# Two blocks of FIR-filtered modulated convolution and feed-forward on eight cores: block 1's conv sums reach the head order by indirect DMAs instead of one-hot products

## The chip, the cores and the metric

One Trainium2 chip, eight cores. The batch of 128 is split, 16 samples to a core; no core talks to another. The metric is the device time in microseconds (us) of the slowest core, smaller is better. A core has TensorE (PE in the rows; PEld is its weight load), VectorE (DVE), ScalarE (ACT), GpSimd (POOL) and SyncE (SP), which only issues DMAs. ScalarE and GpSimd issue DMAs too, each on a queue of its own.

## The reference, cut to what matters

```python
# x: (128, 32, 512), cond_512: (128, 64)
def cond(x, style, weights, biases, mod_w, mod_b):     # 4 modulated, demodulated convs, kernel 3, 32 channels
    for i, typ in enumerate(('same', 'upsample', 'same', 'downsample')):
        x = _layer(x, style, weights[i], biases[i], mod_w[i], mod_b[i], typ)
    return x
def ffn0(x, w_gate_up, w_down):                        # 512 -> 2 x 1376 -> 512
    g = x @ w_gate_up.T
    return (silu(g[..., :1376]) * g[..., 1376:]) @ w_down.T
def ffn1(x, up, down, perm):                           # 16 heads of 32, 32 -> 128 -> 32
    t = x[:, perm].reshape(-1, 16, 32)
    t = gelu(einsum('bhd,hdm->bhm', t, up))
    t = einsum('bhm,hmd->bhd', t, down).reshape(-1, 512)
    return t[:, argsort(perm)]
x = x + ffn0(cond0(x))
x = x + ffn1(cond1(x))
```

The permutation mixes the 512 positions of a row, and each (sample, channel) pair is a row of its own.

## The kernel before, in words

A core holds 16 samples of 32 channels, 512 columns of tokens (TOK), as four groups (SUBS) of four samples. The four convs of a block are folded into one linear map per sample, with 12 taps over blocks of J = 4 positions. **Start** (to about 53 us on core 4): style products, a few products on zeros (`keep_warm`, L988, counts in WARM_UPS), the taps' three steps for both blocks (`step`, L532 to L549, and `step_end`, L565 and L567), block 0's conv. The first step takes the seed rows that VectorE writes (`first_matrix`, L505). **Block 0's feed-forward** (to 143.4 us) is 11 pieces of high/low split fp32r products (L886 to L888); its four output groups go to banks 4 to 7, and VectorE adds the residual (`add_residual`, L1307).

**Block 1**, where nearly all of the change lies, runs in this order:

- SyncE stores each group of the new residual `res` (`store_x1`, L924) and loads it back in the conv's layout (`load_blocks`, L932), part by part, in one queue.
- TensorE's order is written out by hand. It turns `res` with 128 x 128 transposes (`turn`, L1099, four groups of four), does the conv of sixteen samples (`convolve`, L814) and, between them as BETWEEN says, the four stages of the small network for the rows at both ends of a sample (`net_products`, L628), whose values VectorE computes (`net_values`, L716 to L770). A fifth stage turns them to rows (L650). ScalarE and VectorE split the rows into high and low parts (L784, L791), four each, and TensorE adds them to each group's bank (`add_edges`, L822).
- ScalarE copies the turned residual (L1225); SyncE stores it to `x_columns` (L944); GpSimd gathers its permuted rows into `picked` with four indirect DMAs (L975).
- ScalarE and VectorE split the conv sums into z_hi and z_lo (L834, L839), and TensorE brings them into the heads' order by one-hot matrices (`permute`, L1133, 40 products), which GpSimd made during the feed-forward (L971). VectorE copies each quarter (L1324).
- For each quarter q of four heads: `heads_up` (L1148), four products of 32 rows by 512 tokens, one in each bank of four; four Gelus on ScalarE (L1236); `heads_down` (L1159), four products into 32 partitions each; VectorE adds the picked residual (L1329); GpSimd scatters the quarter to the output (L980).

The order of the heads on TensorE before:

```python
permute(0); permute(1, [0]); heads_up(0); permute(1, [1]); permute(2); heads_up(1)
permute(3); heads_up(2); heads_down(0); heads_down(1); heads_up(3)
for n in range(2, len(sum_parts)): heads_down(n)
```

## Time and profile before

| | us |
|---|---|
| median of 3 runs | 189.36 (189.04 to 189.63) |
| the profiled execution's own time | 187.53 |
| its span, slowest core (core 4) | 185.4 |
| spans of all cores | 182.5 to 185.4 |
| busy in the span: PE, DVE, ACT, POOL | 171.8, 74.8, 56.3, 72.5 |

A span runs from the first to the last instruction of a core in the profiled execution. The execution's own time holds 2.1 us around it (187.53 - 185.4). Times in the text are us from the span's start on core 4 unless another core is named. PE's busy share of 93% is an average: up to 143 us TensorE works without a gap worth naming, and behind that it shares the path with others.

### The profile page before, as it was taken

What the parts mean: (1) busy time and instruction counts of PE and PEld (TensorE: products, weight loads), DVE (VectorE), ACT (ScalarE), POOL (GpSimd) and SP (SyncE); (2) the same over time, 40 slices, a digit from 0 to 9 for tenths busy, and PEclk for the clock granted to TensorE, in tenths of its full rate; (3) what the DMA queues carried; (4) which work ended last, traced back from release to release, by engine and by line L of the source; (5) the groups of instructions that cost most, each with busy time, mean ns of one, the idle gap of its engine ahead of it and who ended that gap; (6) DMA issues with size and microseconds to landing.
All of it is one profiled execution on the core that took longest, in us unless ns stands there. A gap on an engine that the chain in (4) does not pass through costs nothing.

```text
span 185.4 us, 2555 instructions; the slowest of 8 cores (182.5 to 185.4 us)
## 1 busy us (share of the span) xinstructions
PE 171.8 (93%) x980; PEld 134.6 (73%) x980; DVE 74.8 (40%) x188; ACT 56.3 (30%) x99; POOL 72.5 (39%) x76
## 2 busy tenths in 40 slices
PE   6399999999899999999999999999999999999760
PEld 5265757987768888888888888886788999776110
DVE  7676679457532223123030312512322363732411
ACT  6123097005313143218131323013100314515450
POOL 3485770079500854581725527930000003500142
PEclk9855999999999999999999999999999999999996
DMA  6489808842439996235030000000026443700023
GB/s 128 147 200 294 305 2 234 226 196 82 130 72 348 273 307 219 41 147 173 3 124 0 0 0 4 0 0 0 0 113 170 118 165 125 195 27 0 0 113 117
DMA packets 13276, 22.24 MB, mean 120 GB/s; under 512 B 1776, under 2 KB 8560, under 8 KB 12880
## 3 DMA queue, kind: packets, MB, share of 16 engines
q1 hardware_dynamic: 10064, 13.49, 24.7%
q10 hardware_dynamic: 2560, 6.49, 11.3%
q0 software_dynamic: 640, 2.10, 3.4%
q8 instruction: 8, 0.13, 0.3%
q14 instruction: 4, 0.03, 0.1%
HBM read 14.99 MB, written 3.15 MB: 98 GB/s over the span
## 4 chain that ended last, share of the span: by engine, by line
PE 84%; DVE 5%; DMA 3%; ACT 3%; issue 2%; POOLq 1%; POOL 1%; SPq 0%; ACTq 0%; DVEq 0%
PE bank L886 16%; PE bank L887 16%; PE bank L888 16%; PE bank L814 8%; PE bank L1133 3%; PE bank L628 3%; DVE rows L791 3%; DMA style<-in_style 3%; PE bank L538 2%; PE bank L1148 2%; PE bank L539 2%; ACT hid L1236 2%; PE bank L532 2%; PE bank L822 1%; PE bank L565 1%
## 5 line engine op out<-in xcount | busy, mean ns | idle before, releaser
L882 POOL TENSOR_TENSOR u_lo<-raw,u_hi 128x1024 fp32r<-128x1024 f32 (+1 forms) x11 | 26.5, 2411 | 47.5 <-ACT d_hi L876 36.5
L888 PE MATMUL bank<-z_hi,u_lo 128*128 128x512 f32 (+1 forms) x84 | 32.7, 390 | 0.0
L886 PE MATMUL bank<-z_hi,u_hi 128*128 128x512 f32 (+1 forms) x84 | 32.7, 389 | 0.0
L887 PE MATMUL bank<-z_lo,u_hi 128*128 128x512 f32 (+1 forms) x84 | 32.7, 389 | 0.0
L1292 DVE TENSOR_TENSOR hid<-hid,bank 128x512 f32<-128x512 f32 (+1 forms) x11 | 7.6, 688 | 57.1 <-PE bank L888 57.1
L814 PE MATMUL bank<-taps,xin 128*126 128x128 f32 (+1 forms) x192 | 23.7, 277 | 0.0
L814 PEld LDWEIGHTS bank<-taps,xin 128*126 128x126 f32 (+1 forms) x192 | 22.2, 190 | 1.4 <-issue 1.4
L1212 ACT ACTIVATE hid<-bank 128x512 f32<-128x512 f32 (+1 forms) x11 | 6.6, 598 | 38.1 <-PE bank L888 33.7
L888 PEld LDWEIGHTS bank<-z_hi,u_lo 128*128 128x128 f32 (+1 forms) x84 | 15.6, 185 | 3.5
L887 PEld LDWEIGHTS bank<-z_lo,u_hi 128*128 128x128 f32 (+1 forms) x84 | 15.6, 185 | 3.5
L886 PEld LDWEIGHTS bank<-z_hi,u_hi 128*128 128x128 f32 (+1 forms) x84 | 15.6, 185 | 3.5
L975 POOL DMA_INDIRECT picked<-x_columns,pcol_i x4 | 4.0, 1009 | 34.5 <-DMA x_columns<-columns 33.6
L887 PE MATMUL bank<-d_lo,hid_hi 128*128 128x512 f32 (+1 forms) x44 | 17.2, 390 | 0.0
L886 PE MATMUL bank<-d_hi,hid_hi 128*128 128x512 f32 (+1 forms) x44 | 17.2, 390 | 0.0
L888 PE MATMUL bank<-d_hi,hid_lo 128*128 128x512 f32 (+1 forms) x44 | 17.1, 389 | 0.0
L876 ACT ACTIVATE u_hi<-raw 128x1024 fp32r<-128x1024 f32 (+1 forms) x11 | 11.4, 1036 | 18.0 <-PE bank L888 10.9
L882 POOL TENSOR_TENSOR d_lo<-raw,d_hi 128x512 fp32r<-128x512 f32 (+1 forms) x11 | 14.1, 1286 | 0.0
L980 POOL DMA_INDIRECT out_y<-picked,pcol_i x4 | 3.9, 985 | 18.5 <-DVE picked L1329 18.2
L1236 ACT ACTIVATE hid<-bank 128x512 f32<-128x512 f32 x16 | 8.3, 603 | 9.4 <-PE bank L1148 7.0
L784 ACT ACTIVATE rows<-bank 3x512 fp32r<-3x512 f32 x8 | 4.7, 590 | 18.9 <-PE bank L650 18.8
L886 PEld LDWEIGHTS bank<-d_hi,hid_hi 128*128 128x128 f32 (+1 forms) x44 | 8.3, 188 | 1.8
L888 PEld LDWEIGHTS bank<-d_hi,hid_lo 128*128 128x128 f32 (+1 forms) x44 | 8.3, 188 | 1.7
(151 smaller groups left out, 244.2 us busy)
## 6 DMA issues: line engine op xcount, KB each, us to landing
raw<-in_gu ACTq DMA_DIRECT2D x7, 512.0 KB, 6.0
raw<-in_dn ACTq DMA_DIRECT2D x7, 256.0 KB, 6.3
raw<-in_gu SPq DMA_DIRECT2D x3, 512.0 KB, 7.9
taps<-taps SPq DMA_DIRECT2D x8, 192.0 KB, 3.5
taps<-taps SPq DMA_DIRECT2D x4, 288.0 KB, 3.3
xin<-in_xc SPq DMA_DIRECT2D x1, 1024.0 KB, 8.7
res<-in_xr SPq DMA_DIRECT2D x1, 1024.0 KB, 5.2
x_rows<-res SPq DMA_DIRECT2D x4, 256.0 KB, 2.5
```

Of the source, the lines that this page charges most:

```text
L628: last = MM(dst.rearrange("p g s n -> p (g s) n"), bd[:, l * KT + k, :], src.rearrange("p g s n -> p (g s) n"), start=(n == 0), stop=(n == ...
L791: V.tensor_tensor(dst, src, high.bitcast(F32), ALU.subtract).then_inc(edge_sems[L].rows_ready, 1)
L814: MM(dst[0:n], xin[:, b, 1 + s:1 + s + n], taps[:, J * (1 - s):J * (2 - s), CH * b:CH * (b + 1)], start=(bb == 0 and s == 1), stop=False)
L876: last = nc.scalar.activation(high, src, ACT.Copy)
L882: last = G.tensor_tensor(low, src, high.bitcast(F32), ALU.subtract)
L886: MM(dst, a_hi, b_hi, start=first, stop=False)
L887: MM(dst, a_hi, b_lo, start=False, stop=False)
L888: return MM(dst, a_lo, b_hi, start=False, stop=final)
L1133: last = MM(perm_banks[q % 2][:, own], gather[:, j, P * q:P * (q + 1)], (z_hi, z_lo)[part][:, j, own], start=(part == 0 and hh == 0 and j ...
L1212: nc.scalar.activation(hid[0:m, c % 2, :], pair(c)[0][0:m, :], ACT.Silu).then_inc(S.act_done, 1)
L1236: nc.scalar.activation(hid1[:, h % NH, :], head_banks[h % HPQ][:, :], ACT.Gelu).then_inc(N.act_done, 1)
L1292: V.tensor_tensor(hid[0:m, c % 2, :], hid[0:m, c % 2, :], pair(c)[1][0:m, :], ALU.mult).then_inc(S.mul_done, 1)
```

## The change

**Block 1's conv sums.** The conv's last product now closes the bank (no edge rows are added there). ScalarE copies each group, unsplit, to `z1` in order of position. SyncE stores each half of the tokens (two groups) to DRAM `z1_rows[part]`, and GpSimd gathers four quarters of each half by indirect DMAs into `tp`.

```diff
-                MM(dst[0:n], ..., start=(bb == 0 and s == 1), stop=False)
+                whole = L == 1 and bb == GB - 1 and s == -1
+                last = MM(dst[0:n], ..., start=(bb == 0 and s == 1), stop=whole)
+                if whole:
+                    last.then_inc(N.conv_ready, 1)
...
+    def store_z(part):
+        sp.wait_ge(N.z_high, SUBS // 2 * (part + 1))
+        by_block = z1_rows[part].rearrange("(n j) t -> n (j t)", j=J)
+        src = z1[:, part].rearrange("n j t -> n (j t)")
+        sp.dma_start(by_block[1:NBLK - 1], src[0:INNER]).then_inc(N.z_out[part], 16)
+        sp.dma_start(by_block[0:NBLK:NBLK - 1], src[INNER:P]).then_inc(N.z_out[part], 16)
```

**GpSimd.** One one-hot matrix (of the 12 edge rows by position) in place of four; eight gathers of half the width; the last scatters add in DRAM.

```diff
-    for j in range(J):
-        G.tensor_scalar(gather[:, j, :], prow[:], poscol[:, j:j + 1], None, ALU.is_equal).then_inc(N.onehot, 1)
-    pool.wait_ge(N.columns_out, 16)
+    G.tensor_scalar(seg_of[:], prow[:], seg_value[:, 0:1], None, ALU.is_equal).then_inc(N.onehot, 1)
+    pool.wait_ge(S.second_ready, NF)
+    G.memset(edges_raw[:], 0.0).then_inc(N.edges_padded, 1)
+    for part in range(2):
+        pool.wait_ge(N.z_out[part], 32)
+        for q in range(J):
+            G.indirect_dma_start(tp[:, q, part * HN:(part + 1) * HN], None, z1_rows[part],
+                                 bass.IndirectOffsetOnAxis(ap=pcol_i[:, q:q + 1], axis=0)
+                                 ).then_inc(N.picked[part][q], 16)
+    pool.wait_ge(N.columns_out, 16 * GB)
     for q in range(J):
-        G.indirect_dma_start(picked[:, q, :], None, x1_columns, ...)
-    for q in range(J):
-        pool.wait_ge(N.out_ready, q + 1 + (q == J - 1))
-        G.indirect_dma_start(out, ..., picked[:, q, :], None).then_inc(N.out_done, 16)
+        pool.wait_ge(N.out_ready, J + q + 1)
+        G.indirect_dma_start(out, ..., sums[:, q, :], None, compute_op=ALU.add).then_inc(N.out_done, 16)
```

**The residual.** TensorE's transposes, ScalarE's copies and the store to x_columns go. VectorE turns 32 x 32 squares, and SyncE stores the residual to the output itself (in another order of the tokens, which the host undoes).

```diff
+    def turn(g):
+        dve.wait_ge(S.out_ready, g + 1)
+        V.transpose(columns[:, :, g, :], res[:, g, :].rearrange("p (k n) -> p k n", n=CH)).then_inc(N.columns_ready, 1)
...
     load_blocks(sp, 0)
     store_x1(2)
-    load_blocks(1)
     store_x1(3)
-    load_blocks(2)
+    store_z(0)
     sp.wait_ge(N.columns_ready, SUBS)
-    sp.dma_start(x1_columns..., columns[:]...)
+    by_place = out.rearrange("(k n j) (b t) -> b n j k t", k=J, j=J, b=GB)
+    for b in range(GB):
+        sp.dma_start(by_place[b], columns[CH * b:CH * (b + 1)]...).then_inc(N.columns_out, 16)
+    store_z(1)
```

VectorE's turn(0) and turn(1) stand behind add_residual(1) and (2), turn(2) and turn(3) behind net_values stages 1 and 2. ScalarE now issues load_blocks(1) and (2) before its copies `keep_z(0)`, `keep_z(1)`, one high part of the edge rows (128 x 512), `keep_z(2)`, `keep_z(3)`.

**Edge rows and heads.** Stage 4 of the small network writes the inner row and the differences of both end rows to it (three VectorE operations in place of two), and stage 5 turns 32 columns in place of 3. There are eight units, four quarters of the first half of the tokens, then four of the second. For a unit, two products of 128 x 256 put its edge rows in a bank, VectorE adds them to the gathered sums, and heads_up goes in two halves.

```diff
+    def edges(u):
+        if u >= 2: pe.wait_ge(N.t_ready, u - 1)
+        MM(dst, seg_of[:, P * q:P * (q + 1)], edges_hi[:, own], start=True, stop=False)
+        MM(dst, seg_of[:, P * q:P * (q + 1)], edges_lo[:, own], start=False, stop=True).then_inc(N.perm_ready, 1)
+    def heads_up(u, half):
+        if half == 0:
+            pe.wait_ge(N.t_ready, u + 1)
+            if u >= 2: pe.wait_ge(N.act_done, 2 * (u - 1))
+        else:
+            pe.wait_ge(N.first_ready, HPQ * u + 2)
+        for r in range(2 * half, 2 * half + 2): MM(head_place(u, r), up[...], tp[quarter, q, own]).then_inc(N.first_ready, 1)
...
+    edges(0) edges(1) wait(z_high, SUBS) up(0,0) up(0,1) edges(2) up(1,0) edges(3) up(1,1) down(0)
+    up(2,0) edges(4) up(2,1) down(1) up(3,0) edges(5) up(3,1) down(2) down(3)
+    up(4,0) edges(6) up(4,1) up(5,0) edges(7) up(5,1) down(4) up(6,0) up(6,1) down(5) up(7,0) up(7,1) down(6) down(7)
...
+    for u in range(J): rows_of_heads(u)      # VectorE: tp = edge bank + tp, 128 x 256
+    for u in range(J): keep_sums(u)          # VectorE: copy of the sums, 128 x 256
+    for u in range(J, 2 * J - 1): rows_of_heads(u)
+    keep_sums(J); rows_of_heads(2 * J - 1)
+    for u in range(J + 1, 2 * J): keep_sums(u)
```

(The order of the calls is shown on few lines here.) A Gelu still takes 128 x 512: two heads by 256 tokens, sixteen in all. A unit's first Gelu waits for three of its four products, the second for all four.

**Start.** Block 0's first step uses 128 rows in place of 96 (the seed's last 32 are cleared by a GpSimd memset of 128 x 512, `below_seeds`) and its last product writes 128 columns of the array in place of 32. Two more products on zeros come behind the style products, one more behind the sums: WARM_UPS goes from (6, 1, 4) to (6, 3, 5). BETWEEN goes from (1, 2, 3, 3, 1, 5) to (1, 2, 3, 3, 1, 6). VectorE masks the permutation (an `and` of 128 x 512) behind feed-forward piece 4, before GpSimd's cast.

## Rows read from the trace of the kernel before

**Rows 1.** Spans and granted clock of two cores of the eight.
```profile
core 3: 182.5 us, clock 0.991
core 4: 185.4 us, clock 0.964
```
**Rows 2.** Chain of waits, core 4, block 1's conv: start, us, what.
```profile
143.45 0.88 PE bank L1099 x8
144.33 0.66 PE bank L814 x6
...
145.65 0.44 PE bank L1099 x4
...
155.63 0.02 issue
...
159.33 0.94 PE bank L822 x3
160.27 0.86 PE bank L814 x6
161.13 0.42 PE bank L822
161.55 0.67 PE bank L1133 x4
```
**Rows 3.** Timeline, core 4, block 1's heads: start, us, engine, line, operation, idle before.
```profile
164.82 1.14 PE L1148 MATMUL bank<-tp,up 32*128 32x512 f32 x8
...
165.96 2.07 ACT L1236 ACTIVATE hid<-bank 128x512 f32<-128x512 f32 x4 [3.77 <-PE bank L1148]
...
179.92 1.07 PE L1159 MATMUL bank<-hid,hd 128*32 128x256 f32 x16 [1.11 <-ACT hid L1236]
180.63 0.91 DVE L1329 TENSOR_TENSOR picked<-bank,picked 128x256 f32<-128x256 f32 x2 [1.06 <-PE bank L1159]
182.10 0.98 POOL L980 DMA_INDIRECT out_y<-picked,pcol_i  x1 [1.29 <-DVE picked L1329]
```
**Rows 4.** Timeline, core 4, the last operation of the small network's stage 4.
```profile
154.22 0.25 DVE L770 TENSOR_SCALAR net_sum<-net_sum,style 128x48 f32<-128x48 f32 x1
```
**Rows 5.** Timeline, core 4, products with 32 columns of weights, at the start.
```profile
4.59 0.50 PE L336 MATMUL bank<-style 128*32 128x32 f32 x32 [0.62 <-DMA style<-in_style]
```
**Rows 6.** Groups by line, 145 to 186 us: busy, mean ns of one, idle before.
```profile
L834 ACT ACTIVATE z_hi<-bank 128x512 fp32r<-128x512 f32 x4 | 2.2, 598 | 1.9 <-PE bank L822 1.9
```
**Rows 7.** DMA issues of the page: count, KB each, median us to landing.
```profile
x_rows<-res SPq DMA_DIRECT2D x4, 256.0 KB, 2.5
x_columns<-columns SPq DMA_DIRECT2D x1, 1024.0 KB, 4.6
```
**Rows 8.** Timeline, core 4, the last of the four gathers.
```profile
159.68 0.95 POOL L975 DMA_INDIRECT picked<-x_columns,pcol_i  x1 [0.31 <-issue]
```
**Rows 9.** Half-microsecond stretches, core 4: busy by engine, PE clock, DMA share, GB/s.
```profile
140.50:141.00 0.50, 0.50 (x3) 0.39 (x3) 0.06 (x1) 0.00 (x0) 0.00 (x0) 1.00 0.92 220
...
144.00:144.50 0.50, 0.50 (x7) 0.50 (x6) 0.50 (x2) 0.50 (x2) 0.00 (x0) 1.00 0.59 78
...
162.50:163.00 0.50, 0.50 (x6) 0.50 (x6) 0.45 (x1) 0.00 (x0) 0.00 (x0) 1.00 0.27 107
...
183.50:184.00 0.50, 0.00 (x0) 0.00 (x0) 0.00 (x0) 0.00 (x0) 0.00 (x0) 0.50 0.77 319
```
**Rows 10.** Timeline of core 4: products on zeros, a first step, feed-forward's first product.
```profile
10.34 2.02 PE L988 MATMUL bank<-idle 128*128 128x128 f32 x8
...
14.13 1.22 PE L532 MATMUL bank<-h,lifts 96*128 96x256 f32 x2
...
53.16 0.50 PE L1004 MATMUL bank<-z_hi,u_hi 128*128 128x512 f32 x1
```
**Rows 11.** Timeline of core 3: the same first step and first product.
```profile
12.46 0.70 PE L532 MATMUL bank<-h,lifts 96*128 96x256 f32 x2
...
50.42 0.50 PE L1004 MATMUL bank<-z_hi,u_hi 128*128 128x512 f32 x1
```

More of the change, by code:

```diff
@@ L60 @@
 HPQ = P // CH
-NH = 2 * HPQ
 SEG = 3
@@ L564, in step_end @@
             if st == 0:
-                last = MM(a[own, HN:2 * HN], lift1[L][:, P:P + CH], r0[L][:, half], start=True, stop=True)
+                rows_in, whole = FIRST_ROWS[L], own.start == P - CH
+                last = MM(a[:, HN:2 * HN] if whole else a[own, HN:2 * HN],
+                          lift1[L][rows_in, CH if whole else P:P + CH], seeds[L][rows_in, half], start=True, stop=True)
             else:
@@ new lines, in heads_up @@
+                def heads_up(u, half):
+                    part, q, own = units[u]
+                    if half == 0:
+                        pe.wait_ge(N.t_ready, u + 1)
+                        if u >= 2:
+                            pe.wait_ge(N.act_done, 2 * (u - 1))
+                    else:
+                        pe.wait_ge(N.first_ready, HPQ * u + 2)
+                    for r in range(2 * half, 2 * half + 2):
+                        quarter = slice(CH * r, CH * (r + 1))
+                        MM(head_place(u, r), up[quarter, q, :], tp[quarter, q, own], start=True, stop=True
+                           ).then_inc(N.first_ready, 1)
@@ L1157, in heads_down @@
+                def heads_down(u):
+                    part, q, own = units[u]
+                    pe.wait_ge(N.act_done, 2 * (u + 1))
+                    if u >= 2:
+                        pe.wait_ge(N.out_ready, u - 1)
                     for r in range(HPQ):
                         h = HPQ * q + r
-                        last = MM(sum_banks[n % 2][CH * r:CH * (r + 1), own], hd[:, h, :], hid1[:, h % NH, own],
+                        last = MM(sum_banks[u % 2][CH * r:CH * (r + 1), own], hd[:, h, :], hid1[:, h, own],
@@ L1177, in _ @@
-                for n in range(2, len(sum_parts)):
-                    heads_down(n)
+                heads_up(3, 0)
+                edges(5)
+                heads_up(3, 1)
+                heads_down(2)
+                heads_down(3)
+                heads_up(4, 0)
+                edges(6)
+                heads_up(4, 1)
+                heads_up(5, 0)
+                edges(7)
+                heads_up(5, 1)
+                heads_down(4)
+                heads_up(6, 0)
+                heads_up(6, 1)
@@ L1180, in _ @@
+                heads_down(5)
+                heads_up(7, 0)
+                heads_up(7, 1)
+                heads_down(6)
+                heads_down(7)
             @block.scalar
@@ L1332, in _ @@
-                for q in range(J):
-                    rows_of_heads(q)
-                dve.wait_ge(N.picked, 16 * J)
-                for n in range(len(sum_parts)):
-                    add_picked(n)
-BETWEEN = (1, 2, 3, 3, 1, 5)
-WARM_UPS = (6, 1, 4)
+                net_values(dve, 1, link, 1)
+                turn(SUBS - 2)
+                net_values(dve, 1, link, 2)
+                turn(SUBS - 1)
+                net_values(dve, 1, link, 3)
+                net_values(dve, 1, link, 4)
@@ new lines, in _, with rows_of_heads @@
+                dve.wait_ge(edge_sems[1].rows_high, 1)
+                V.tensor_tensor(edges_lo, net_bank[:, :], edges_hi.bitcast(F32), ALU.subtract
+                                ).then_inc(edge_sems[1].rows_ready, 1)
+                def rows_of_heads(u):
+                    part, q, own = units[u]
+                    dve.wait_ge(N.perm_ready, u + 1)
+                    dve.wait_ge(N.picked[part][q], 16)
+                    V.tensor_tensor(tp[:, q, own], edge_banks[u % 2][:, own], tp[:, q, own], ALU.add
+                                    ).then_inc(N.t_ready, 1)
@@ new lines, in keep_sums @@
+                def keep_sums(u):
+                    part, q, own = units[u]
+                    dve.wait_ge(N.sum_ready, u + 1)
+                    src = sum_banks[u % 2][:, :].rearrange("d (g b c) -> d b g c", g=SUBS, b=GB)
+                    dst = sums[:, q, :].rearrange("d (b g c) -> d b g c", g=SUBS, b=GB)
+                    groups = slice(SUBS // 2 * part, SUBS // 2 * (part + 1))
+                    V.tensor_copy(dst[:, :, groups, :], src[:, :, groups, :]).then_inc(N.out_ready, 1)
@@ L1345, in shared_layouts @@
+                for u in range(J):
+                    rows_of_heads(u)
+                for u in range(J):
+                    keep_sums(u)
+                for u in range(J, 2 * J - 1):
+                    rows_of_heads(u)
+                keep_sums(J)
+                rows_of_heads(2 * J - 1)
+                for u in range(J + 1, 2 * J):
+                    keep_sums(u)
+BETWEEN = (1, 2, 3, 3, 1, 6)
+WARM_UPS = (6, 3, 5)
 def shared_layouts(w, perm, up, down, w_gate_up, w_down):
```

268 lines of the change are left out of this document (125 added, 143 removed).

## The prediction

> **What bounds the kernel now.** I read the cores first: core 4 sets the span with 185.4 us, core 3 needs 182.5 [rows 1]. Then the chain of waits, for what lies on the path from block 0's end. Up to 143.4 us TensorE streams the feed-forward, which the change doesn't touch. Behind it the chain passes through the turns of the residual (0.88 + 0.44 + 0.44 us), the conv samples (0.66 us each) and the small network; from 155.63 to 159.33 it waits for the edge rows, which ScalarE and VectorE split in turns, and then adds them; at 161.55 the one-hot products begin [rows 2]. Then the timeline of the heads: the first heads_up starts at 164.82, the last scatter at 182.10 [rows 3]. So block 1's tail is a serial path of TensorE, VectorE and ScalarE, 42 us long. The reader is to see that TensorE's busy share says little there: the edge-row wait is filled with conv samples and yet stands on the path.
>
> **The change, part by part, on core 4.**
>
> *Conv.* 143.45 to 161.55 is 18.10 us. The turns go: 1.76. From 155.63 on, the wait (3.70), the edge products and the sample between them (0.94 + 0.86 + 0.42) go, 5.92, and six bare samples stand in their place, 6 x 0.66 = 3.96 [rows 2]. That leaves 14.38: the sums would be whole at 157.85. Added: stage 4's third VectorE operation, 0.25 [rows 4], delays the turn of the edge rows by about 0.3, as it starts right behind that stage. The turn itself loads 32 weight columns in place of 3; 32 such loads with their products took 0.50 us in all at the start [rows 5], so it costs 0 to 0.5 more, and I take 0.2. So 158.4. ScalarE's copy of the last group takes 0.60 [rows 6]; the first heads_up waits for it: 159.1, where it was 164.82, **5.7 us earlier**. Below this, the gathered rows and the edge rows must be there; see the next parts.
>
> VectorE's four new turns of 128 x 512 have no row. As a 128 x 512 pass like ScalarE's they take 0.6 [rows 6]; a bound above is three times that, 1.8. Two lie beside the feed-forward's end. The other two lie in the small network, between stages whose products follow behind two and three conv samples (1.3 and 2.0 us), which cover 0.6 but at 1.8 each would let out about 1.5. I take 0. The mask on VectorE and the one-hot matrix (one in place of four) lie beside the feed-forward, where both engines wait for TensorE. The loads of the next blocks move from SP's queue to ScalarE's: behind them there stand keep_z(0) and (1), which have sums at 147.5 and 150.9; the last load should be issued by 149.5, since the fourth store no longer waits for loads ahead of it. That gives both copies by 151.5.
>
> *Stores and gathers.* store_z(0), 512 KB, goes out at 151.6. A 256 KB store landed in 2.5 us, one of 1,024 KB in 4.6 [rows 7], so 3.2: 154.8. GpSimd's pitch was 0.95 + 0.31, and the last gather, issued at 159.68, still moved data at 162.7 [rows 8, 9], so 3.0 from issue to landing for 256 KB; half of that size, 2.6. The first half's gathers land at 157.4, 158.7, 160.0 and 161.2, and the units want them at 158.6, 160.1, 161.7, 163.3. They are hidden by a microsecond or more. store_z(1) goes out at 159.1 and lands at 162.3; its gathers land from 164.9 to 168.7. The first is wanted at 167.5, the last at 171.6: hidden by 2.6 us. Between the two stores, SP's queue carries the residual, 1 MB in pieces of 512 bytes. Loads with such pieces moved 220 GB/s when the stretch was full [rows 9], so 4.8 us from 152.4 on, done before store_z(1).
>
> *Heads.* Durations: four products with 256 columns deliver 0.71 after their start (179.92 to 180.63), and hold TensorE 0.53 (1.07 for two such sets); a Gelu 0.52 (2.07 for four), two of them 1.1; a VectorE operation of 128 x 256 0.45 (0.91 for two) [rows 3]. I give a half heads_up the same 0.71; below it lies half of the full one's 1.14 (164.82 to 165.96), above it 1.14. The second half waits for the first's results; the edge products (four of 256 columns began in 0.67 [rows 2]) fit into that wait. Worked through in the written order, starts are: up(0) 159.1 and 159.8, up(1) 160.5 and 161.2, down(0) 161.7, up(2) 162.15, down(1) 163.3, up(3) 163.75 and 164.5, down(2) 164.9. down(3) needs both Gelus of unit 3, 165.2 to 166.3, and delivers at 167.05. VectorE's order then puts keep_sums(3) ahead of rows_of_heads(4): up(4) at 168.0, a gap of a microsecond for TensorE. up(5) 169.1, down(4) 170.5, up(6) 170.95, down(5) 172.1, up(7) 172.55 and 173.3, last Gelus 174.0 to 175.1, down(7) 175.15, its sum 175.85, copied 176.3, scatter issued 176.4. That is 17.3 us from the first heads_up, and before it was 17.3 too (182.10 - 164.82). **No gain and no loss here**: the 40 one-hot products go, 16 shorter edge products come, and the smaller units wait more often for each other. If each half took 1.14, four waits on the path would add 1.7; at 0.57, take off 0.6. TensorE works 1.6 us of each 2.15, more densely than before in the last 10 us, where its clock was 1.00 up to 182.0, so I let the clock be.
>
> *The last scatter.* Before, it took 3.3 us from issue to the end of the span (182.10 to 185.4), its data moving around 183.5 to 184.3 [rows 1, 3, 9]. Adding in DRAM has no row. At 0 it costs no more than a plain scatter; the bound above is a whole gather in front of it, 3.0 [rows 8, 9]. Nearest is one more pass of the data, 0.8 to 1.0: **+1.0**. The Trainium skill's page "Collectives: The Full Stack", section "The bandwidth ceiling: the fold count and why AG ≠ RS ≠ AR", says an adding DMA costs double because each piece is read from two sources on one ring, not because of the add. By that rule the last scatter's 0.8 us of data becomes 1.6, a sum 0.2 lower than mine; no row here shows it.
>
> *Start.* Extra products on zeros: eight passes took 2.02 and were followed at once by the first step [rows 10], so one more product (two passes) behind the sums costs 0.5; the two behind the style products fall in idle time. GpSimd's memset lies in a wait for a DMA. Against it, the first steps ran at two paces: 1.22 us for two passes on core 4, 0.70 on core 3, and core 3 came to the feed-forward 38.0 us after that step, core 4 39.0 [rows 10, 11]. Their mean clocks are 0.964 and 0.991 [rows 1]. The change puts more products ahead of the steps and widens the steps themselves; whether slow cores then reach the quick pace sooner no row says. Worth between +0.5 and -2.0; I take **-0.5**.
>
> **Sum:** -5.7 + 0 + 1.0 - 0.5 = -5.2 us, a span of 180.2. The profiled execution took 187.53, so 182.3 by its own time; it lay 1.8 under the median of the runs, 189.36, and the same difference from the median gives **184.2**.
>
> **The rivals.**
>
> 1. *The clock gives more.* If all cores step as core 3 does and meet the feed-forward as early (50.42 against 53.16 [rows 10, 11]), the start gives 2.7 in place of 0.5: 182.0. For it: core 4 is the slowest by its start alone. Against it: a part of that is a late DMA, which no product mends.
>
> 2. *The gathers end last.* The residual's store lies ahead of store_z(1) in one queue. Some stretches with 512-byte pieces moved 78 GB/s [rows 9]; at that pace 1 MB takes 13.4 us, to 165.8. The second store then lands at 168.6, the last gather at 175.0, and from there an add, two halves, two Gelus, heads_down and a copy (0.45 + 1.42 + 1.1 + 0.71 + 0.45) lead to a scatter at 179.1 in place of 176.4: 186.9. Against it: those stretches were also thinly filled.
>
> 3. *Slower: the adding scatters queue up.* The first of four can go out at 171.7. If each holds the DMA engines for D, the last ends at about 173.2 + 4D, and about 0.8 later the program. Plain ones have D = 0.85 and are hidden. With the start's 0.5 taken off, the span passes 185.4 from D = 3.0 on; at 3.5 and 4 it is 2 and 4 us over, about 192.4 in the middle. Against it: it needs more than three times a plain scatter's time, and a gather plus a scatter make two.
>
> 4. *Nothing comes of it.* TensorE may be released early and each wait reappear in ScalarE's copies and the order of the units: 189.4. For it, the units already cost what the one-hot products did.
>
> **How the numbers follow.** Forecast 0.60 (own range 182.8 to 186.2: scatter 0 to 3, turns 0 to 1.5, units -0.6 to 1.7, not all at once); rival 1 0.14; rival 2 0.15; rival 3 0.07; rival 4 0.04. The range, 181.3 to 187.6, takes in the first three. A difference of 0.3% (0.6 us) is about what a measurement of this kernel can tell from no change. Faster 0.89 (forecast, rivals 1 and 2), same 0.04 (rival 4), slower 0.07 (rival 3).
>
> **What would show it.** Right: no L1099 and L1133 groups; first heads_up 5 to 6 us earlier relative to the feed-forward's end; VectorE's turns at about 0.6; VectorE waiting for the edge products and not for a DMA ahead of rows_of_heads; 17 us from first heads_up to last scatter; 4 to 5 us behind its issue. Wrong: waits for tp's DMAs ahead of units 4 to 7 (rival 2); the last scatter more than 6 us from the end (rival 3); PE clock at 0.5 among the units; the small network's products waiting for VectorE.

## The result, and the profile after

The kernel after takes 203.3 us in the median, the kernel before beside it 189.2: a ratio of 1.073 (95% interval 1.067 to 1.079), slower by 14 us. The forecast was 184.2, with 187.6 as its upper end. Medians in this text are of all executions; ratios leave out executions in which the cores of one die ran slower at a lower clock, save for the first kernel of experiment 1, where all did.

All cores are late, and on all of them TensorE's clock is lower than in [rows 1] (spans and granted clock; core 7 is the slowest):

```profile
core 2: 198.8 us, clock 0.888
core 7: 201.4 us, clock 0.895
```

The timeline of core 7 after the change. Beside [rows 3]: the first heads_up (now L1160, halves of 256 tokens), heads_down (L1171), the copies of the sums and the four adding scatters (L1016); ahead of them the end of the conv, the first gather and the sum of gathered and edge rows (L1381):

```profile
140.55 0.39 PE L908 MATMUL bank<-d_hi,hid_lo 96*128 96x512 f32 x1
...
141.96 0.90 PE L832 MATMUL bank<-taps,xin 128*128 128x128 f32 x6 [1.02 <-DMA xin<-x_rows]
...
144.15 0.71 DVE L1354 STREAM_TRANSPOSE columns<-res 128x512 f32<-128x512 f32 x1
...
151.25 3.89 SPq L975 DMA_DIRECT2D out_y<-columns  x4
...
152.86 4.25 PE L832 MATMUL bank<-taps,xin 128*128 128x128 f32 x36
...
154.34 1.19 POOL L1010 DMA_INDIRECT tp<-z_rows,pcol_i  x1 [25.15 <-DMA z_rows<-z]
...
157.26 0.60 ACT L1263 ACTIVATE z<-bank 128x512 f32<-128x512 f32 x1 [2.17 <-PE bank L832]
...
160.12 0.75 DVE L1381 TENSOR_TENSOR tp<-bank,tp 128x256 f32<-128x256 f32 x2 [5.72 <-issue]
160.69 1.47 PE L1160 MATMUL bank<-tp,up 32*128 32x256 f32 x8 [3.10 <-DVE tp L1381]
...
166.49 1.22 PE L1160 MATMUL bank<-tp,up 32*128 32x256 f32 x4
...
169.52 1.08 PE L1171 MATMUL bank<-hid,hd 128*32 128x256 f32 x8
...
184.25 1.63 POOL L1016 DMA_INDIRECT out_y<-sums,pcol_i  x1 [16.65 <-DVE sums L1390]
...
190.74 1.56 POOL L1016 DMA_INDIRECT out_y<-sums,pcol_i  x1 [1.90 <-DVE sums L1390]
191.04 0.42 DVE L1390 COPY sums<-bank 128x256 f32<-128x256 f32 x1 [0.81 <-PE bank L1171]
196.07 1.57 POOL L1016 DMA_INDIRECT out_y<-sums,pcol_i  x1 [3.77 <-issue]
```

Read it from the top. The conv needs 16.2 us from the feed-forward's end (140.94) to its last product (157.11). The last copy of the conv's sums ends at 157.86, but TensorE starts the heads at 160.69: VectorE started only at 160.12 on the sum that needs the first gather, issued at 154.34; its edge products were done by then (157.35), so it is the gather that it waited for, though the row names nothing. The heads then take 30.8 us, to the end of the last copied sum at 191.46; before, the same way was 16.7 us long (164.82 to 181.54 [rows 3]). Behind it come 9.9 us in which only scatters run. "Issue" in front of the last scatter is 3.77 us in which GpSimd waits for nothing that the program says.

Where the heads' time went stands in the stretches of the same core (busy time of each engine, PE clock, DMA share, GB/s):

```profile
154.00:157.00 3.00, 3.00 (x30) 3.00 (x29) 0.39 (x1) 0.60 (x1) 2.16 (x2) 1.00 0.99 253
157.00:160.00 3.00, 0.58 (x5) 0.38 (x4) 0.00 (x0) 0.60 (x1) 1.89 (x2) 1.00 0.88 164
160.00:162.00 2.00, 1.25 (x8) 0.63 (x8) 0.75 (x2) 0.00 (x0) 0.00 (x0) 1.00 0.87 293
164.00:166.00 2.00, 2.00 (x14) 0.80 (x13) 0.42 (x1) 0.43 (x1) 1.51 (x2) 0.50 0.30 82
180.00:190.00 10.00, 9.66 (x50) 3.53 (x54) 1.38 (x4) 4.24 (x8) 3.21 (x2) 0.50 0.33 33
...
198.00:199.00 1.00, 0.00 (x0) 0.00 (x0) 0.00 (x0) 0.00 (x0) 0.00 (x0) 0.50 0.98 59
199.00:200.00 1.00, 0.00 (x0) 0.00 (x0) 0.00 (x0) 0.00 (x0) 0.00 (x0) 0.50 0.95 168
```

The clock is at 1.00 (2.4 GHz) to 162 and at 0.50 (1.2 GHz) from 164 to the end, though TensorE is busy for 2.00 of 2.00 us, and later for 9.66 of 10. A half heads_up reads 1.22 us in place of 0.70, a heads_down 1.08 in place of 0.64. The Trainium skill, page "TensorE: Matmul & The Clock Gate", section "What's actually happening", says that the array's default is the throttled state and that activity releases it; here the column of busy time reads 2.00 of 2.00 us beside a clock of 0.50, so that column alone doesn't forecast the clock. And from 154 to 160 the DMA engines are 0.88 to 0.99 full: the residual's store of 1 MB shares them with the gathers.

Against the forecast, step by step on this core: start -2.0, conv +1.2, gather +2.9, heads +13.6, scatters +5.5, together 21.2 us; forecast span 180.2, measured 201.4. The forecast was made for core 4 and is compared with core 7 here, which matters for the start alone (see below).

### The profile page after: what moved, and what is told of

It reads as the page before. It is cut to its first block, busy times and chain, and to the rows that moved or that the text cites. A ratio compares the mean times of both kernels' runs of the same rounds, so it can differ in the third digit from the quotient of the medians.

```text
span 201.4 us, 2606 instructions; the slowest of 8 cores (197.9 to 201.4 us)
## 1 busy us (share of the span) xinstructions
PE 180.4 (90%) x998; PEld 136.3 (68%) x998; DVE 74.3 (37%) x194; ACT 52.9 (26%) x92; POOL 74.8 (37%) x79
## 4 chain that ended last, share of the span: by engine, by line
PE 75%; DVE 7%; issue 6%; DMA 6%; ACT 1%; POOLq 1%; SPq 1%; POOL 1%; DVEq 0%
PE bank L908 13%; PE bank L906 13%; PE bank L907 13%; PE bank L1160 8%; PE bank L832 7%; PE bank L1171 3%; PE bank L639 3%; DMA xin<-x_rows 2%; DMA style<-in_style 2%; PE bank L1143 1%; DVE rows L808 1%; DVE h L599 1%; PE bank L555 1%; PE bank L1024 1%; DMA x_rows<-res 1%
## 5 line engine op out<-in xcount | busy, mean ns | idle before, releaser
L832 PE MATMUL bank<-taps,xin 128*126 128x128 f32 (+1 forms) x192 | 23.6, 277 | 1.1 <-DMA xin<-x_rows 1.0
L1160 PE MATMUL bank<-tp,up 32*128 32x256 f32 x64 | 17.2, 671 | 4.2 <-DVE tp L1381 4.0
L1010 POOL DMA_INDIRECT tp<-z_rows,pcol_i x8 | 7.8, 981 | 30.6 <-DMA z_rows<-z 29.0
L906 PE MATMUL bank<-d_hi,hid_hi 128*128 128x512 f32 (+1 forms) x44 | 17.2, 390 | 0.0
L907 PE MATMUL bank<-d_lo,hid_hi 128*128 128x512 f32 (+1 forms) x44 | 17.2, 390 | 0.0
L1016 POOL DMA_INDIRECT out_y<-sums,pcol_i x4 | 6.3, 1585 | 23.7 <-DVE sums L1390 19.9
L1160 PEld LDWEIGHTS bank<-tp,up 32*128 32x128 f32 x64 | 7.1, 289 | 11.6 <-issue 7.6
L1390 DVE COPY sums<-bank 128x256 f32<-128x256 f32 x8 | 3.4, 424 | 20.1 <-PE bank L1171 20.1
## 6 DMA issues: line engine op xcount, KB each, us to landing
taps<-taps SPq DMA_DIRECT2D x8, 192.0 KB, 3.6
```

Source lines behind the costliest of these rows:

```text
L832: last = MM(dst[0:n], xin[:, b, 1 + s:1 + s + n], taps[:, J * (1 - s):J * (2 - s), CH * b:CH * (b + 1)], start=(bb == 0 and s == 1), stop= ...
L906: MM(dst, a_hi, b_hi, start=first, stop=False)
L907: MM(dst, a_hi, b_lo, start=False, stop=False)
L1010: G.indirect_dma_start(tp[:, q, part * HN:(part + 1) * HN], None, z1_rows[part], bass.IndirectOffsetOnAxis(ap=pcol_i[:, q:q + 1], axis=0)) ...
L1016: G.indirect_dma_start(out, bass.IndirectOffsetOnAxis(ap=pcol_i[:, q:q + 1], axis=0), sums[:, q, :], None, compute_op=ALU.add).then_inc(N. ...
L1160: MM(head_place(u, r), up[quarter, q, :], tp[quarter, q, own], start=True, stop=True).then_inc(N.first_ready, 1)
```

## The experiments

Three theories were open, all of them possibly true together: the clock (T1), the adding scatters (T2), the gathers behind the residual's store (T3). Each kernel was timed beside the kernel before, whose median moved between 189.2 and 191.0 from one group of runs to the next; ratios are against it, with 95% intervals.

**1. Filler in the wait.** Fourteen products on zeros between the conv's last sum and the first heads_up; then, in a second kernel, two more between the halves of units 2 to 7.

```diff
+for _ in range(14): MM(bank[4][:, 0:P], idle, idle)     # ahead of heads_up(0, 0)
+pe.wait_ge(N.out_ready, u - 1)                                # second kernel: the bank must be free
+for _ in range(2): MM(sum_banks[u % 2][:, 0:P], idle, idle)   # second kernel: between the halves
```

> Fourteen products on zeros (3.0 us at full clock) fill TensorE's wait between the edge products and the first heads_up (157.4 to 160.7 us in the changed kernel's trace). Theory 1, the clock: that wait lets TensorE's clock fall to half, and it stays there for all eight units. Then the granted clock stays 1.00 past 163 us, a half heads_up takes 0.7 in place of 1.22 us, first heads_up to last copied sum 17 to 19 us in place of 30.8, and the time falls by 10 to 13 us, to 190 to 193. Rival, the units: eight small units that wait for each other are slow by themselves; then the clock may stay up, but the stretch stays over 26 us and the time falls by under 4. Third possibility: the heads' products of 32 rows and 32 columns don't hold the clock; then it falls some microseconds later and the gain is 2 to 6 us.

> As warm_gap, and two more products on zeros (0.43 us at full clock) in each unit from the third on, in the wait between the two halves of heads_up. If the clock holds without them, this is 0 to 2 us slower than warm_gap. If the heads' own products don't hold the clock, this one holds it (or holds it longer) and is 3 to 8 us faster than warm_gap. Rival, the units: within 2 us of the changed kernel.

Measured: 201.8, ratio 1.059 (1.054 to 1.064), and 202.3, ratio 1.062 (1.056 to 1.067). Little is won, which fits the first text's third possibility best (a later fall, 2 to 6 us), and the second filler didn't bring its 3 to 8 us. But the cores now differ. The first kernel's stretches, core 1 (span 190.5 us), then core 4 (199.1):

```profile
163.00:166.00 3.00, 3.00 (x28) 1.38 (x26) 0.58 (x2) 1.82 (x4) 1.33 (x2) 1.00 0.40 119
175.00:180.00 5.00, 3.26 (x34) 1.07 (x32) 1.27 (x3) 2.17 (x4) 4.26 (x3) 1.00 0.59 63
...
163.00:166.00 3.00, 3.00 (x18) 1.18 (x14) 0.64 (x2) 1.09 (x2) 2.39 (x3) 0.57 0.38 111
175.00:180.00 5.00, 5.00 (x28) 2.29 (x26) 0.43 (x1) 1.49 (x3) 0.00 (x0) 0.50 0.01 3
```

The same program at two clocks: core 1 keeps 1.00 through the heads and needs 20.1 us from the first heads_up to the last copied sum (159.3 to 179.4), core 4 falls at 163 to 0.50 and needs 29.5 (159.8 to 189.3). The second kernel shows the same: cores 0, 1 and 7 keep 1.00 to 183 us or later and need 23.6 to 24.7 us, cores 3, 4 and 5 fall at 173 and need 29.9 to 30.8. So the clock is worth about 9 to 11 us (29.5 or 30.8 less 20.1), and even at full clock the heads are 2.9 longer than the 17.2 forecast. The idle gap alone is not the cause: on core 4 it was filled. With it filled the clock does fall later, though: at 162.0 to 183.1 us, where in the changed kernel it fell at 158.8 to 162.6. The slowest core sets the time, so some good cores change nothing.

**2. Filler everywhere.** Also ahead of each heads_down, and eight products ahead of unit 4; each filler waits for its bank to be free.

```diff
+for _ in range(2): MM(sum_banks[u % 2][:, 0:P], idle, idle)   # every unit's halves, every heads_down
+for _ in range(8): MM(sum_banks[0][:, 0:P], idle, idle)       # ahead of heads_up(4, 0)
```

> The changed kernel with products on zeros in every wait of the heads: 14 ahead of the first heads_up, 2 between the halves of each unit, 2 ahead of each heads_down, 8 ahead of unit 4. If the clock theory is right and these hold it on all cores: 1.00 up to the last sum, first heads_up to last copied sum 18 to 23 us on every core (30.8 in the changed kernel, 19.7 on the two cores of warm_gap that kept their clock), and a time of 190 to 194 us, 9 to 13 under the changed kernel. If whole-array products don't matter for it, the clock falls on some cores all the same at 162 to 175 us and the time stays at 200 to 203.

Measured: 205.0, ratio 1.075 (1.066 to 1.085). The clock stayed at 1.00 to 189 us on every core, and the heads still took 28.5 to 29.5 us: the filler stood on TensorE's path and cost what the clock gave back. The filler holds the clock, but at this price it is no gain. As it adds whole-array products and closes TensorE's waits at once, it doesn't say which of the two holds it.

**3. What held the clock before.** The kernel before, with only the first of four terms of each one-hot sum left (30 of 40 products left out, so that the heads get incomplete rows).

```diff
-for j in range(J): last = MM(perm_banks[q % 2][:, own], gather[:, j, ...], ...)
+for j in range(1): last = MM(perm_banks[q % 2][:, own], gather[:, j, ...], ...)
```

> The kernel before, with 30 of its 40 one-hot products left out (of each sum over four position groups only the first term stays, so the heads get incomplete rows). Theory: it is the one-hot products of 128 rows and 128 columns, spread between the heads until 168 us, that kept the clock at 1.00 there; in the kernel before it falls only at 178 to 183, about 10 us behind the last of them. With few of them the clock falls at 168 to 173, the units behind it pay double, and the 6 to 8 us of products taken off the path give back only 2 to 5: 185 to 188. Rival (the clock falls in the changed kernel for its idle gap or its half-sized units alone): the clock stays at 1.00 until the heads are all but done, and the kernel ends 6 to 8 us earlier, 182 to 184.

Measured: 190.3, ratio 1.011 (1.005 to 1.017). Three quarters of the one-hot products gone, and the kernel is slower by 1%. Its stretches, core 7:

```profile
150.00:155.00 5.00, 5.00 (x68) 4.60 (x67) 1.86 (x7) 0.00 (x0) 1.18 (x1) 1.00 0.52 213
...
160.00:165.00 5.00, 4.57 (x14) 2.96 (x14) 2.69 (x5) 2.17 (x4) 0.00 (x0) 0.60 0.06 25
165.00:170.00 5.00, 4.55 (x14) 1.82 (x13) 1.38 (x2) 1.51 (x4) 0.00 (x0) 0.50 0.00 0
170.00:175.00 5.00, 3.33 (x14) 1.10 (x13) 1.38 (x2) 2.62 (x6) 0.00 (x0) 0.50 0.00 0
175.00:180.00 5.00, 4.43 (x24) 1.02 (x24) 1.18 (x2) 1.29 (x3) 0.31 (x1) 0.69 0.00 0
180.00:185.00 5.00, 2.97 (x32) 0.92 (x32) 1.02 (x3) 2.84 (x6) 2.58 (x3) 1.00 0.26 105
```

The clock falls at 158.9 to 164.0 us, depending on the core, where the kernel before held 1.00 to 179 or later; a whole heads_up reads 2.09 us for 1.14. It fell earlier than the theory had it (168 to 173), which is why the time missed the 185 to 188 on the slow side. Neither halves nor gathers nor adding scatters of the change are in this kernel.

Is it the missing products that did it? On six cores the fall comes 0.9 to 3.4 us behind the first one-hot product. On cores 6 and 7 it comes ahead of that product (core 7: fall at 161.0, first product at 163.5), within 0.8 us of the end of a wait of TensorE of 2.4 and 2.0 us, so there it has another cause. What the products do shows better in the return. In a kernel that has all 40 (the one with adding scatters in experiment 4) the clock also fell ahead of the heads on cores 4 and 6, at 159.5 and 158.6, and was back at 162.9 and 162.1. With 10 of 40 it came back only at 172.5 to 178.1, and in the changed kernel never. This is T1 in the kernel before: the one-hot products were no mere load, they kept or soon brought back the full clock.

They are not the whole of it. The return in this kernel comes behind the end of the last one-hot product, on seven cores by 4.0 us or more (core 7: 173.9, and the clock is back at 178.1). From then on TensorE has only heads_up and heads_down, as wide as before the change, and the clock holds to the last sum. The half-width products of the changed kernel did not bring it back in the 29 us that core 7 still needed to its last sum. Whole-width heads without one-hot products were not tried, so the smaller size of the heads' products stands beside the missing products as a cause.

**4. The scatters.** The changed kernel with plain scatters (the residual is left out of the output); the kernel before with adding ones (the output then also holds what stood there); the changed kernel with twice the room for GpSimd's descriptors.

```diff
-    sums[:, q, :], None, compute_op=ALU.add)
+    sums[:, q, :], None)
```
```diff
-    picked[:, q, :], None)
+    picked[:, q, :], None, compute_op=ALU.add)
```
```diff
-FIRST_BYTE, LINE = 1152, 2048
+FIRST_BYTE, LINE = 2176, 2048
-dynamic_dma_scratch_size=1024
+dynamic_dma_scratch_size=2048
```

> The four last scatters only write; the stored residual is not added (left out of the output). Theory on the end: an adding scatter holds the DMA engines for 2.7 us in place of 0.85 and needs so much of GpSimd's descriptor space that the fourth waits for the third to finish. Then GpSimd's scatter falls from 1.57 to about 1.0 us, the last one starts within 0.5 us of its sum and ends the span 3.3 us after its start (9.9 us from the copied sum to the end become 3.9), and the time falls by 5 to 7 us, to 196.5 to 198.5. Rival, the scatters were late for the units' pace alone: a fall under 1.5 us. The clock and the units' stretch (30.8 us) stay as they are under both.

> The kernel before with its four last scatters made adding ones, and nothing else (the output then holds what the output tensor had before, plus the result: that part is not the reference's). TensorE's clock stays at 1.00 up to the last sums here, so the adding scatter's price stands alone. Theory on the end: each holds the DMA engines for 2.7 us, GpSimd needs 1.6 in place of 1.0 us for one, and the fourth waits until the third has landed: issued some 3 to 5 us after its sum. The time rises by 5 to 7 us over before. Rival, that the price of 5 us in the changed kernel comes with its slower units: a rise under 2.5 us, as one more pass over 256 KB would give.

> The changed kernel with twice the room for GpSimd's DMA descriptors (2,048 bytes a partition in place of 1,024). If the fourth adding scatter waited 3.8 us at its issue because the third's descriptors still filled the room, that wait goes: it starts within 0.6 us of its sum, and the span ends 2 to 3 us earlier, as its data then only queue behind the third's. If the DMA engines themselves or the semaphores hold it, nothing changes (within 0.6 us). Adding scatters still take 1.57 us on GpSimd and 2.7 us of DMA each under both.

Measured: 196.9, ratio 1.029 (1.019 to 1.039); 195.6, ratio 1.032 (1.023 to 1.042); 199.4, ratio 1.063 (1.056 to 1.070). So adding in DRAM costs about 6 us in either kernel (6.4 and 5.5 by the medians, 8 and 6 by the ratios; on core 7 the way from the last copied sum to the end falls from 9.9 to 3.8 us without it). GpSimd's timeline, core 7, of the kernel before with adding scatters:

```profile
174.86 1.63 POOL L980 DMA_INDIRECT out_y<-picked,pcol_i  x1 [16.53 <-DVE picked L1329]
176.76 1.60 POOL L980 DMA_INDIRECT out_y<-picked,pcol_i  x1 [0.27 <-issue]
179.25 1.57 POOL L980 DMA_INDIRECT out_y<-picked,pcol_i  x1 [0.90 <-DVE picked L1329]
185.15 1.55 POOL L980 DMA_INDIRECT out_y<-picked,pcol_i  x1 [4.33 <-issue]
```

and of the changed kernel with the larger room:

```profile
188.49 1.56 POOL L1016 DMA_INDIRECT out_y<-sums,pcol_i  x1 [1.90 <-DVE sums L1390]
190.32 1.57 POOL L1016 DMA_INDIRECT out_y<-sums,pcol_i  x1 [0.27 <-issue]
```

An adding scatter holds GpSimd for 1.57 us in place of 0.98 [rows 3], and the fourth waits 4.33 us (3.77 after the change) for nothing that the program names. With twice the room it follows the third at once: the wait was for room for descriptors. The larger room gives 2 us by the ratios, 4 by the medians, 2.7 on core 7 (9.9 to 7.2 us from the last copied sum to the end); so a third to two thirds of the 6 us are that wait, and the rest is the slower transfer.

**5. The residual's store.** The changed kernel with the store of the residual moved behind the second store of conv sums in SyncE's queue.

```diff
 store_z(0)
+store_z(1)
 for b in range(GB): sp.dma_start(by_place[b], columns[...])
-store_z(1)
```

> The residual's four stores (1 MB in pieces of 512 bytes) stand behind store_z(1) in SyncE's queue, so the first half's gathers have the DMA engines for themselves. Theory: those stores are why the first gather landed 5.7 us after its issue (154.34 to 160.05) in place of the 2.6 predicted. Then it lands 2.5 to 3.5 us after its issue, the first heads_up starts by 158.5, TensorE's wait shrinks to under 1 us and, if the clock theory holds, the clock stays at 1.00 for the first units: the time falls by 8 to 13 us. If the wait shrinks but the heads' own products don't hold the clock: by 3 to 7 us. Rival, the gathers of 1 KB rows are slow by themselves: 5 us to landing as before, and no change beyond 1 us.

Measured: 198.4, beside 191.0 for the kernel before. Core 4's timeline, the first gather, the first sum that needs it and the first heads_up:

```profile
151.38 1.19 POOL L1010 DMA_INDIRECT tp<-z_rows,pcol_i  x1 [23.68 <-DMA z_rows<-z]
...
154.85 0.42 DVE L1381 TENSOR_TENSOR tp<-bank,tp 128x256 f32<-128x256 f32 x1 [2.99 <-DMA tp<-z_rows,pcol_i]
...
155.46 1.47 PE L1160 MATMUL bank<-tp,up 32*128 32x256 f32 x8 [0.41 <-DVE tp L1381]
```

The first gather is there within 3.5 us of its issue in place of 5.8 (VectorE may have waited for the edge products, which end at the same time), and TensorE is idle for 0.4 us ahead of the heads in place of 3.1. T3 holds, with the gain of its second case (3 to 7 us). The clock falls all the same, on core 6 at 159.0 with TensorE busy throughout, so the wait ahead of the heads is not needed for the fall. But on the other seven cores the fall comes later than in the changed kernel, at 164.5 to 169.0, each time during another wait of TensorE (0.9 to 1.6 us, between the units) or within 2.3 us of its end, and their heads take 24.4 to 28.1 us. So a part of what the late store gives is clock, and waits have a part in when it falls.

**6. Together, and a form without adding scatters.** Filler, late store and plain scatters in one kernel (the residual is left out of the output); and a kernel with the whole computation, in which four more gathers bring the residual into the place of the stored sums, VectorE adds it and the scatters are plain.

```diff
+G.indirect_dma_start(rest[:, q, :], None, x1_columns, ...)      # behind the second half's gathers
+V.tensor_tensor(dst, dst, src, ALU.add)                         # first half: one more add for each quarter
+V.tensor_tensor(dst, bank, rest, ALU.add)                       # second half: in place of the copy
```

> The changed kernel with three of the earlier edits at once: 14 products on zeros in TensorE's wait, the residual's store behind the second store of conv sums, and plain scatters (the residual is left out of the output). Each alone took off 1.5, 4.9 and 6.4 us. If they act on different stretches they add up: 203.3 - 12.8 = 190.5, so 189 to 192. If the clock's fall is the common cause and only moves, less: 194 to 196.

> The changed kernel without adding scatters, doing the whole computation: the residual goes to a buffer of its own behind the second store of conv sums, four more gathers bring it back into the place of the stored sums, VectorE adds it (in the copy of the second half's sums, and in four extra operations for the first half's), and the last scatters are plain; 14 products on zeros fill TensorE's wait. Theory (adds cost 6, the residual's store in front of the gathers 2 to 5, the clock the rest): 203.3 - 6 - 3 - 1.5 + 2 for the extra operations = 192 to 196. Rival (the late residual is now what ends last, or the extra gathers collide): 197 or more, with VectorE waiting for the last of the four new gathers.

Measured: 195.3 and 196.9, beside 189.5; both above their theory; the first lies in its text's other case, that the clock's fall only moves (194 to 196). The trace of the first, core 4, names one reason:

```profile
154.53 0.42 DVE L1383 TENSOR_TENSOR tp<-bank,tp 128x256 f32<-128x256 f32 x1 [3.00 <-PE bank L1144]
...
155.03 3.36 PE L1183 MATMUL bank<-idle 128*128 128x128 f32 x28 [0.30 <-ACT z L1265]
...
158.32 1.50 PE L1160 MATMUL bank<-tp,up 32*128 32x256 f32 x8
```

The wait that the filler was to fill was gone, and its 3.4 us stood in front of the heads. How the heads run at full clock, the second kernel shows on core 3, which held it to 182 us:

```profile
163.88 0.70 PE L1167 MATMUL bank<-tp,up 32*128 32x256 f32 x4
...
164.51 0.39 PE L1150 MATMUL bank<-z_lo,seg_of 128*128 128x256 f32 x1
...
164.94 0.70 PE L1167 MATMUL bank<-tp,up 32*128 32x256 f32 x4
165.57 0.64 PE L1178 MATMUL bank<-hid,hd 128*32 128x256 f32 x8
...
166.14 0.70 PE L1167 MATMUL bank<-tp,up 32*128 32x256 f32 x4
```

One unit stands 2.26 us behind the other (163.88 to 166.14), with TensorE busy throughout: half 0.63, edge products 0.43, half 0.63, heads_down 0.57.

Two more kernels without filler test the reason:

```diff
-for _ in range(14): MM(bank[4][:, 0:P], idle, idle)
```

> The changed kernel with plain scatters (the residual is left out of the output) and the residual's store behind the second store of conv sums, and no filler products. In the run with all three edits the first heads_up began 3.8 us behind the first sum of edge rows, since the 28 filler passes (3.4 us) stood on TensorE's path when the wait they were to fill was gone. Theory (scatter and store act on different stretches, and the filler cost what it stood in the way): 203.3 - 6.4 - 4.9 = 192.0, so 191 to 193.5, below the 195.3 with filler. Rival (the clock's fall takes all of it): 195 or more.

> The kernel with the residual gathered into the place of the stored conv sums, plain scatters and a late store of the residual, now without the filler products; the whole computation. Theory: the filler stood on the path with 3 us and held the clock on some cores alone, so 196.85 becomes 193 to 195.5. Rival (the filler paid for itself by holding the clock): 196.5 to 199.

Measured: 192.8 beside 189.2 (expected 192.0), and 193.6, ratio 1.027 (1.017 to 1.038). Both theories held. So T2 and T3 add up, 203.3 to 192.8, where the four executions spread from 189.9 to 193.4. What is left above the kernel before, with a better start and a shorter conv in hand, is the clock. The first kernel's trace, of the execution of 189.9 us, shows it: the clock was at 0.50 for most of the heads on seven of eight cores, whose spans are 183.9 to 187.9 us; the one core that held it, core 3, has 181.1, less than any core of the kernel before (182.5 to 185.4):

```profile
core 3: 181.1 us, clock 0.978
core 4: 187.3 us, clock 0.937
```

**7. The start, and the start with the turns.** The kernel before with the change's start alone, in two groups of runs; then with VectorE's turns as well.

```diff
-WARM_UPS = (6, 1, 4)
+WARM_UPS = (6, 3, 5)
+G.memset(seeds[0], 0.0).then_inc(below_seeds, 1)
-MM(a[:, 0:HN], lift1[L][:, 0:P], r0[L][:, half], ...)
+MM(a[:, 0:HN], lift1[L][rows_in, 0:P], seeds[L][rows_in, half], ...)
```
```diff
-    last = nc.tensor.transpose(turn_banks[...], res[:, g, P * j:P * (j + 1)], ident)
-    nc.scalar.activation(columns[:, :, P * g:P * (g + 1)], turn_banks[...], ACT.Copy)
+    V.transpose(columns[:, :, g, :], res[:, g, :].rearrange("p (k n) -> p k n", n=CH))
```

> The kernel before with the change's start alone (128 rows and columns in block 0's first step, 2 and 1 more products on zeros). My prediction gave it -0.5 us, between +0.5 and -2.0. If the clock at the start comes up earlier on the slow cores, the feed-forward's first product starts on all cores by about 50.5 to 51.5 us (before: 50.1 to 53.2) and the time falls by 0.5 to 2 us. In the changed kernel's trace that product starts at 51.8 to 53.3: if the start's work only adds, the time rises by 0.3 to 1.5 us, and the first products of all cores start between 51.5 and 53.5.

> The kernel before with the change's start alone (whole-width first step, three and five warm-up passes in place of one and four), again and with more rounds. Theory: all cores reach the feed-forward at 49 to 50.5 us in place of 50 to 53, and nothing else moves: 1 to 3 us faster, a ratio of 0.985 to 0.995. Rival (the gain seen before lay in the scatter between runs): 1.00, with an interval that holds it.

> The kernel before with two parts of the change: its start, and VectorE's turns of the residual in place of TensorE's transposes and ScalarE's copies (the residual's columns go to the buffer of before in 512-byte pieces). The one-hot products, the whole-width heads and the plain scatters stay. Theory (each part is worth what the trace of the changed kernel shows: start 1.5 to 2 us, turns 1.8 us less the wait for the first blocks, about 1): ratio 0.98 to 0.988 against the kernel before, about 186 to 187 us. Rival (the turns were hidden behind the loads of the next blocks, or the thin residual store now ends last): no gain over the start alone, ratio 0.988 to 0.995, with VectorE or GpSimd waiting for the residual's columns.

Measured: 188.0 beside 190.1; 188.0 beside 189.5, ratio 0.988 (0.981 to 0.996); and with the turns **183.8 beside 189.2, ratio 0.976 (0.969 to 0.983)**, a little more than the 0.98 to 0.988 expected. The timeline of core 4 with the start alone, where before there were 1.22 us and 53.16 [rows 10]:

```profile
12.96 0.59 PE L536 MATMUL bank<-h,lifts 128*128 128x256 f32 x2
...
50.10 0.50 PE L1012 MATMUL bank<-z_hi,u_hi 128*128 128x512 f32 x1
```

Core 4 now steps at the quick pace [rows 11] and comes to the feed-forward 3 us earlier. Not all cores do (some steps still take 1.06 us), but all reach it at 49.5 to 51.1 us, where before it was 50.1 to 53.2. (In the changed kernel's trace it is 49.4 to 51.4, not 51.8 to 53.3 as the first text has it.) With the turns, the timeline of core 7:

```profile
140.87 0.90 PE L821 MATMUL bank<-taps,xin 128*128 128x128 f32 x6 [0.48 <-DMA xin<-x_rows]
...
143.22 0.71 DVE L1303 STREAM_TRANSPOSE columns<-res 128x512 f32<-128x512 f32 x1
...
160.97 1.14 PE L1144 MATMUL bank<-tp,up 32*128 32x512 f32 x8
...
178.61 0.98 POOL L990 DMA_INDIRECT out_y<-picked,pcol_i  x1 [1.64 <-DVE picked L1335]
```

From the first heads_up to the last scatter's issue there are 17.6 us, 17.3 before [rows 3]: the heads are untouched and the clock holds through them. TensorE waits 0.48 us for the first blocks, and the sixteen transposes are gone from it. This is the fastest of the kernels tried, and it does the whole computation.

## Why the prediction was wrong, point by point

- **"So I let the clock be"** is the step that failed, and the largest: 9 to 11 us of the 21. It took TensorE's busy time ("1.6 us of each 2.15") for what the clock goes by, and its one row, 1.00 up to 182.0, came from whole-width heads with the one-hot products among them. Those were counted as load that goes. Experiment 3 shows that they also kept the clock or brought it back; how much of the fall is due to the half-width products put in their place stays open. The prediction did list "PE clock at 0.5 among the units" among what would prove it wrong, but gave it no rival and no chance.
- **"17.3 us ... No gain and no loss here"**: at full clock it is 20.1 us. A unit came 1.9 to 2.3 us behind the last, not 1.4 to 1.65 (experiment 6). The durations were taken from rows, but of delivery (0.71), and a half was thought to leave room for its neighbour.
- **The last scatter, "+1.0"**: measured +5.5 on core 7 and about 6 by experiment 4. The bound above, 3.0, was too low, since it priced the last scatter alone. An adding scatter holds the DMA engines for over three times as long as a plain one: summed over half-microsecond stretches, their busy share comes to 2.15 us (198.0 to 200.5, at 59 and then 168 GB/s) against 0.64 (183.5 to 184.5 before); GpSimd needs 0.6 more for each; and the fourth waits for room. The Trainium skill's rule of the page "Collectives: The Full Stack", section "The bandwidth ceiling: the fold count and why AG ≠ RS ≠ AR", two sources read in place of one, made an estimate of 1.6 us from the plain 0.8; this trace shows over three times the plain one, and a slow first half. Rival 3 had the mechanism, scatters queueing up, and a threshold of D = 3.0; D stayed below that, but the rival had no wait for room.
- **"The first half's gathers land at 157.4 ... hidden by a microsecond or more"**: the first took 5.8 us, not 2.6, and cost TensorE 2.8. Without the residual's store beside it it took 3.5 at most, so 2.3 or more are the store's and 0.9 at most the term itself. Rival 2 had that store, but charged it to the second half's gathers, for which nothing waited.
- **Conv, 14.95 us from the feed-forward's end**: 16.2. The samples, the turn of the edge rows (1.08 us, 1.06 before) and VectorE's turns (0.70, forecast 0.6, hidden) came out; the 1.76 us of removed turns had covered the load of the first blocks, which TensorE now awaits for 1.02. So the conv side gave 4.5, not 5.7.
- **Start, -0.5**: the feed-forward's end on core 4, for which it was made, moved from 143.45 to 140.75, 2.7 us, as rival 1 had it. But core 7 ended it at 140.91 before and 140.94 after, so the -2.0 above is a difference between cores; over the slowest cores it is 1.8 us (143.45 to 141.68). In experiment 7 the start alone gives 1.2%, 2 us.
- The sign was wrong since the gains (4.5 us of the conv side and some 2 of the start) were priced by rows of the kernel before and the losses lay in what no row of it showed.

## What to carry to other kernels

Before a dense product is taken off TensorE, ask what keeps the clock up once it is gone: leave it out of the kernel that you have and look at the granted clock. The small products that stay can run at half the clock with a busy share of 1.00, whether for their size or for what is gone beside them, and filler costs what it gives if it stands on the path. An operation that the trace doesn't show and that ends the program needs a bound for the whole queue of them, issue and room included, not for the last one alone. And a change of many parts is worth taking apart: two of this one's parts give 2.4% on their own.

## What the runs showed of the hardware

- The clock fell on different cores at different times, in the same execution of the same program (in experiment 1's first kernel from 162 us on core 3 to 183 on core 2), so that equal cores ended up to 8.6 us apart.
- An adding indirect scatter of 256 KB took some 2.15 us of the time of all 16 DMA engines (a plain one 0.64), with slow and then quick data (59, then 168 GB/s), and GpSimd for 1.57 us; with a scratch size of 1,024 the fourth waited, with 2,048 it did not.
- With 10 of 40 whole-array products the clock fell at 159 to 164 us on all eight cores and came back at 172.5 to 178.1, behind the last of them, under heads of the old width; under the changed kernel's half-width ones it stayed at 0.50.
- A gather of 128 KB landed within 3.5 us of its issue in a free stretch and 5.8 us beside a store of 1 MB.
- VectorE's transpose of 128 x 512 takes 0.70 us, as much as an add of that size (0.69).
